# Four semaphores for the loads of x, a moved issue and a written-out loop in a four-layer convolution kernel

### What is the reference?

```python
# layer 0: 16x16 channel mixing, leaky relu, scaled to its own range over the image
y = einsum('bchw,oc->bohw', gn(x), W2) + b[0]
y = where(y >= 0, y, 0.1 * y)
x = x + (y - min(y)) / (max(y) - min(y) + 1e-8)
# layer 1: a complex 3x3 convolution over the spectrum
X = rfftn(gn(x));  Y = conv_complex(X, w_real, w_imag) + bias;  x = x + irfftn(Y)
# layer 2: 3x3 convolution of x quantized to 8 bits, with one scale for all images
s = max(abs(gn(x))) / 128
x = x + conv3x3(round(clip(gn(x) / s, -127, 127)), weight_int8) * (s * scale_weight) + bias
# layer 3: a circular 3x3 convolution, written with fft2
x = x + real(fft2(einsum(Lw, ifft2(gn(x)))))
```

### Which lines change?

The one semaphore `loaded` becomes four, by tile modulo four, so that the load of a tile waits for the load four tiles earlier instead of the one before it; those who read the tiles wait accordingly. In a turn of SyncE the issue of the `stage` read moves from the front to the end. VectorE's loop over the eight images is written out (its inner loops stay).

```diff
-            loaded = sem("loaded", p1)
+            loaded_0 = sem("loaded_0", p1)
+            loaded = [sem(f"loaded{k}", p1) for k in range(4)]
...
                     def load(b, j, k, n, more):
 
-                        wait_alone(sp, loaded, (b * J + j) * 16, passed)
+                        wait_alone(sp, loaded[k], (b * (J // 4) + n) * 16, passed)
                         wait_alone(sp, tile_stats, (b - 1) * J + j + 1, passed)
                         wait_alone(sp, sq2_done, (b - 1) * J + j + 1 + 4, passed)
                         wait_alone(sp, stored[k], ((b - 1) * (J // 4) + n + 2) * 16, passed)
                         if more:
-                            sp.dma_start(Xf[:, j], image_view(b)[:, :, j]).then_inc(loaded, 16)
+                            sp.dma_start(Xf[:, j], image_view(b)[:, :, j]).then_inc(loaded[k], 16)
                         else:
 
-                            sp.dma_start(Xf[:, j], x2s[0].rearrange("(j s) c w -> (s c) j w", s=BANDS)[:, j]).then_inc(loaded, 16)
+                            sp.dma_start(Xf[:, j], x2s[0].rearrange("(j s) c w -> (s c) j w", s=BANDS)[:, j]).then_inc(loaded[k], 16)
...
                     def turn(b, n, k, g, more, last):
 
-                        if not last and k % 2 == 0 and (4 <= n < J if isinstance(n, int) else True):
-                            stream(b + 2, g * 2 + k // 2, k // 2)
                         if not isinstance(n, int) or n + 4 <= J:
                             row_weights(b, n + 4, k)
                         if not isinstance(n, int) or 2 <= n < J + 2:
                             store(b, n - 2, (k + 2) % 4, g - 1 if k < 2 else g)
                         if 4 <= n < J + 4 if isinstance(n, int) else True:
                             load(b + 1, n - 4, k, g - 1, more)
+                        if not last and k % 2 == 0 and (4 <= n < J if isinstance(n, int) else True):
+                            stream(b + 2, g * 2 + k // 2, k // 2)
...
                     def next_pair(b, p):
 
-                        wait_alone(pe, loaded, ((b + 1) * J + 2 * p + 2) * 16, passed)
+                        for t in range(2):
+                            wait_alone(pe, loaded[(2 * p + t) % 4], ((b + 1) * (J // 4) + p // 2 + 1) * 16, passed)
                         wait_alone(pe, pair_free, (b + 1) * PAIRS + p + 1, passed)
                         mix_pair(p, pE, pS)
...
-                    dve.wait_ge(loaded, J * 16)
+                    for k in range(4):
+                        dve.wait_ge(loaded[k], (J // 4) * 16)
...
-                    with dve.Fori(0, B) as b:
+                    for b in range(B):
                         link = Chain(b * N_IMAGE + links[0])
```

More of the change, by code:

```diff
@@ L297, in _ @@
                             if c:
[L298 to L302, removed]
+                                act.wait_ge(loaded_0, 16 * c)
+                            act.dma_start(Xf[:, 4 * c:4 * c + 4], image_view(0)[:, :, 4 * c:4 * c + 4]).then_inc(loaded_0, 16)
+                        act.wait_ge(loaded_0, 16 * (J // 4))
+                        for k in range(4):
+                            act.sem_inc(loaded[k], 16 * (J // 4))
                     @block.vector
@@ L574, in _ @@
                         sp.wait_ge(stored[k], 16 * (B * J // 4 + 1))
-                    sp.wait_ge(loaded, (B + 1) * J * 16)
+                    for k in range(4):
+                        sp.wait_ge(loaded[k], (B + 1) * (J // 4) * 16)
                 @block.gpsimd
```

### What does the profiler show before the change?

One profiled execution on the slowest core, in us unless ns is written; L12 is line 12 of the kernel. 1 busy time (PEld: TensorE's weight loads), 2 busy tenths in 40 slices (PEclk: granted clock), 3 DMA queues, 4 the chain that ended last, 5 costly groups with the idle time before them and its releaser, 6 DMA issues. The chain is left out here.

```text
span 7033.7 us, 203784 instructions
## 1 busy us (share of the span) xinstructions
PE 5742.6 (82%) x64138; PEld 3678.9 (52%) x64138; DVE 5000.3 (71%) x9849; ACT 4504.5 (64%) x8680; POOL 2727.5 (39%) x4633
## 2 busy tenths in 40 slices
PE   0259968968987896996897898897698898899889
PEld 0037747746764773774675676675243343343334
DVE  7857776767777776776776787787776676676674
ACT  0367656647656665665664654654887778778776
POOL 2145545536545554554553654654011111111112
PEclk9979989989998998998998999998899999999999
DMA  6315524542551551453354154254476676676665
GB/s 179 114 48 164 166 79 121 165 128 74 167 156 48 158 166 58 144 167 103 99 163 145 51 142 125 56 143 113 87 205 169 168 197 167 169 193 180 167 181 132
DMA packets 535643, 959.36 MB, mean 136 GB/s; under 512 B 121946, under 2 KB 126682, under 8 KB 532826
## 3 DMA queue, kind: packets, MB, share of 16 engines
q1 hardware_dynamic: 471898, 815.99, 42.4%
q10 hardware_dynamic: 63104, 134.23, 6.2%
HBM read 560.66 MB, written 287.60 MB: 121 GB/s over the span
## 5 line engine op out<-in xcount | busy, mean ns | idle before, releaser
L868 PE MATMUL pM<-gw,xh 64*128 64x256 f16 (+1 forms) x24960 | 1153.4, 247 | 205.3 <-DMA back<-c_back 205.0
L1570 PE MATMUL pC<-xs,taps 128*128 128x512 f16 x4608 | 1093.8, 382 | 106.4 <-DMA xhalo<-xs 101.3
L868 PEld LDWEIGHTS pM<-gw,xh 64*128 64x128 f16 x24960 | 981.7, 96 | 352.9 <-DMA back<-c_back 230.7
L604 POOL TENSOR_TENSOR X<-X,zo 128x256 f32 (+1 forms) x512 | 370.9, 724 | 1494.5 <-DVE X L1015 1494.5
L1570 PEld LDWEIGHTS pC<-xs,taps 128*128 128x128 f16 x4608 | 448.6, 98 | 669.5 <-DVE xs L1619 90.2
L1466 POOL TENSOR_TENSOR xn<-xn,one_col 128x1 f32<-128x1 f32 x520 | 170.7, 328 | 1402.0 <-ACT xn L1500 1402.0
L775 PE MATMUL pM<-X,mix0s 64*64 64x512 f32 x2304 | 529.9, 632 | 183.9 <-DVE X L987 108.7
L589 POOL TENSOR_TENSOR X<-X,rl 128x512 f32 x384 | 478.0, 1274 | 517.3 <-ACT rl L635 517.0
L1486 ACT ACTIVATE scaled<-X,qbias,qscale 128x512 f32 (+1 forms) x512 | 411.1, 804 | 356.3 <-DMA X<-after_layer 289.4
L1015 DVE SCALAR_TENSOR_TENSOR X<-pZ,X 128x512 f32 (+1 forms) x512 | 353.9, 691 | 376.2 <-ACT zo L664 374.4
L1508 ACT ACTIVATE xs<-xn 128x1028 f16<-128x1028 f32 x520 | 545.7, 1049 | 88.3 <-POOL xn L1467 87.3
(11 more groups left out here) (236 smaller groups left out, 13835.1 us busy)
## 6 DMA issues: line engine op xcount, KB each, us to landing
gw<-row_weights SPq DMA_DIRECT2D x520, 288.0 KB, 3.6
after_layer<-X SPq DMA_DIRECT2D x512, 256.0 KB
out_dram<-result SPq DMA_DIRECT2D x512, 256.0 KB
stage<-in_x_dram SPq DMA_DIRECT2D x224, 512.0 KB
X<-in_x_dram SPq DMA_DIRECT2D x448, 256.0 KB
X<-after_layer ACTq DMA_DIRECT2D x224, 512.0 KB, 5.8
xhalo<-xs SPq DMA_DIRECT2D x504, 96.4 KB, 3.6
qhalo<-q SPq DMA_DIRECT2D x496, 96.2 KB, 4.0
```

The costliest lines, as they stand in the source:

```text
L604: nc.gpsimd.tensor_tensor(X[:, j, 0], X[:, j, 0], zo[:, k], ALU.add)
L868: nc.tensor.matmul(pY[:, r, col:col + nd * P], row(xh, r)[:, k, p, ri, off:off + P], weights(r, q_, d, nd, ri), start=ri == 0 and off == 1 ...
L1570: nc.tensor.matmul(bank, taps3[:, d, wh], xs[:, h, own, d:d + W], start=d == 0 and n == 0, stop=False)
```

### What were the times without the change?

| what | value |
|---|---|
| median of three runs | 7022.31 us |
| the profiled execution's own time | 7036.58 us |
| its span in the trace | 7033.7 us |
| mean granted TensorE clock, share of full speed | 0.942 |
| PE busy | 5742.6 us (82%) |
| DVE busy | 5000.3 us (71%) |
| ACT busy | 4504.5 us (64%) |
| POOL busy | 2727.5 us (39%) |
| DMA moved | 959.36 MB, mean 136 GB/s |

### What happened to the run time?

Change in run time: -5.3%.

The changed kernel takes 6649.98 us, the median of four runs (6638.8 to 6655.92); the kernel before, timed beside it, takes 7021.38 us. The ratio is 0.9465, with a 95% interval of 0.9444 to 0.9486. The profiled execution took 6655.92 us, its span in the trace is 6653.9 us, and the mean granted clock is 0.952.

What follows compares the result with a forecast made beforehand. TensorE was taken to bound the steps, lacking only timely row weights because SyncE's queue stood for loads of x. 7022 - 180 (steps) - 72 (image ends) - 10 (loop) = 6760 us, range 6660 to 6890 us.

Steps and rivals of the forecast that it cites:

- What bounds the kernel: Layers 0 and 1, long stretch of steps: TensorE busiest, 159.24 of 175 us, lacking only row weights, 15.8 us; SyncE's queue late.
- the gain in the steps: Steps of six images with stage reads: up to 39 us each, some 230 us, taken as 180 us.
- the discount: Steps: 180 us taken instead of some 230, as more transfers in flight will delay some row weights.
- The ends of the images: End of each of eight images: last three loads issued together start TensorE's last pair some 9 us earlier, 72 us in all.
- The written-out loop: VectorE's short chains between phases: writing out the loop removes register arithmetic, counted as 10 us.
- The strongest way to a slower kernel: DMA engines: loads and stage reads ahead of row weights double TensorE's waits, costing 230 us; about 7180 us; slower, chance 0.03.

### Why the time was below the predicted range

The main cause of the 371 us is the loads in flight: SyncE's queue no longer stands for each load of x, and so TensorE runs without a gap through the middle of the steps, the long stretch of an image in which its tiles go through layer 1. With the loads alone put back to one at a time the kernel took 6970.69 us: of the gain of 5.35% only 0.55% was left (ratio 0.9945 in place of 0.9465). By the traces 287 us of steps and 50 us of the ends of images came back. What came late then was not the row weights but the stage reads, which that kernel issues behind the loads: ScalarE stood 686.3 us for them. Loads one at a time cost the steps time only where stage reads ran too: in the seventh image, which has none, the queue of the kernel before stood for its loads for 18.6 us alone and the steps took 405.0 us.

- What bounds the kernel: the prediction said that TensorE bounds the steps, that the only thing it lacks is a timely row weight, and that the queue is late because it stands for loads. This held. TensorE's idle time at the row-weight matmuls went from 205.3 us to 0.0, and in the middle of an image's steps it is busy 175.00 of 175 us, where it was 159.24.
- The step that failed, the gain in the steps: the prediction worked out up to 39 us for each of the six images with stage reads, some 230 us, and took 180, "as more transfers in flight will delay some row weights". The steps fell by 252 us, 42 us for each of these images. No row weight came late: the DMA engines moved 185 GB/s instead of 167, and the queue ran ahead of TensorE with time to spare, also with the stage read put back in front of the row weights (6659.33 us). No row supported the discount. The idle time alone, 205 us, is less than 252 too. Part of the rest is TensorE's clock. In the middle of the steps of those six images its granted clock stood at the lower level (1.2 GHz) for 54.6 us in all in the kernel before, and at no time after. Over the whole of the steps of all images TensorE was busy at the lower level for 144.5 us before and 62.5 us after. The eight matmuls of a pair take 1.98 us at the lower level and 1.09 us at the higher one (2.4 GHz), so by estimate some 37 us went with the 82.0 us. That leaves about 10 us of the 252 not accounted for.
- The ends of the images: the prediction said that the last loads, issued together, let the last pair start some 9 us earlier in each of eight images, 72 us in all. The ends sum to 78.9 us less, but not evenly: 11.6 to 13.4 us in each of the six images with stage reads, 3.7 and 0.3 us in the other two. That the sum came so near is partly luck. The three loads were issued within 4.51 us instead of 10.11, as forecast, but also sooner, because the queue was no longer late when it came to them: at the end that was read, the first went out 3.6 us ahead of the sums over the finished image and not 8.9 us behind. What ends the wait now is VectorE, two reductions of 1.2 us for each of the last pairs on one shared buffer. Of this gain 50 us came back with loads one at a time; the other 28.5 us came back with neither the loop nor the stage read alone put back (114.7 and 112.0 us against 111.9), and which mix of the parts they belong to is open.
- The written-out loop: the prediction counted 10 us for register arithmetic in short chains. The stretch between images fell by 43.7 us, and the reason is another: VectorE stood at the jump back to the loop's start. From an image's last minimum to the next image's first scale it took 4.7 to 10.0 us, where straight code takes 1.7. With the loop alone put back the stretch grew by 23 us over seven jumps and the time was 6689.12 us. The other 21 us of the 43.7 fell to the jump while stage reads were under way: in the kernel before the stretch took 8.1 to 10.0 us at the five jumps with such reads and 4.7 us at the two without. With the loop written out and the loads one at a time it took 1.7 us each time, so writing out the loop takes away all of it.
- The strongest way to a slower kernel was that loads and stage reads in flight make TensorE wait twice as long for each row weight. It did not come: that wait is 0.0 us.

The terms that were too small, 72 us in the steps and 34 us at the loop, are the miss: 180 + 72 + 10 us were forecast, 252 + 79 + 44 us were measured in the trace.

### What carries over to other kernels?

In this kernel a wait that guards one transfer delayed all that stood behind it in the issuing queue: look what a queue stands for (here 52.8 of 175 us for the load before) and what its lateness starves, and let several loads be in flight with a semaphore for each place. When one engine's idle time has a single releaser and another stretch of the same trace shows the engine without a gap, that stretch's rate is a forecast of the new one. Here the steps came to 404.9 to 407.0 us, as in the two images that had lost nothing before (405.0 and 406.7 us), although the DMA engines moved more than in those, 185 GB/s against 141. A discount from it needs a row of its own.

### What did the runs show of the hardware?

The jump back of this long loop cost microseconds on VectorE. Its body holds all of VectorE's code for an image, inner loops among it. The page's row of DMA queue 14, of kind "instruction", counts the following packets in the kernel before, in the changed one and in the one with the loop alone put back:

```profile
q14 instruction: 167, 1.37, 0.1%
```

```profile
q14 instruction: 142, 1.16, 0.1%
```

```profile
q14 instruction: 166, 1.36, 0.1%
```

The loop goes with some 25 more packets, 0.2 MB, over seven jumps, and VectorE stands at each for 3 us more than it does in straight code (34.8 against 11.8 us over seven). In the kernel before, where stage reads were under way at five of the jumps, it stood there for 6.4 to 8.4 us more (8.1 to 10.0 against 1.7 us).
```profile
2950.00:3050.00 100.00, 92.52 (x1463) 73.12 (x1464) 73.33 (x133) 65.60 (x147) 54.03 (x90) 0.97 0.56 166
```

In the changed kernel, without these waits, the clock is 1.00 through the same part of the steps, 1583 to 1883 us. No run here changed the waits and the clock apart from each other.
